# Query weights turned first and centred by VectorE, other contexts turned behind the first scores, and new places for the turned probabilities

**Profile.** The page is one execution under the profiler, slowest core; times in us unless marked ns, Lnnn a source line. Parts: engine busy times, 40 slices in busy tenths (PEclk is TensorE's granted clock), DMA queues, the critical chain, the costliest instruction groups (busy, mean ns, idle before and its releaser), DMA issues.

```text
span 642.5 us, 10415 instructions
## 1 busy us (share of the span) xinstructions
PE 632.0 (98%) x3690; PEld 550.4 (86%) x3690; DVE 462.6 (72%) x925; ACT 235.8 (37%) x500; POOL 274.5 (43%) x261
## 2 busy tenths in 40 slices
PE   7999989999999999999999999999999999999997
PEld 7688878888888888889888888898888888888886
DVE  3788797758876688767877688775896668575444
ACT  5745444323243423333242333434234332423221
POOL 2517476343632346233553336433553334423442
PEclk9999999999999999999999999999999999999999
DMA  7456653523325314233334232253240431243100
GB/s 205 100 183 187 183 149 65 198 72 102 67 35 197 108 67 98 73 129 107 93 71 166 70 137 66 34 199 97 76 99 29 171 108 41 59 121 112 65 2 33
DMA packets 112513, 67.04 MB, mean 104 GB/s; under 512 B 80982, under 2 KB 102255, under 8 KB 112463
## 3 DMA queue, kind: packets, MB, share of 16 engines
q1 hardware_dynamic: 111374, 65.61, 35.6%
q10 hardware_dynamic: 1088, 0.79, 0.4%
HBM read 55.66 MB, written 10.42 MB: 103 GB/s over the span
## 4 chain that ended last, share of the span: by engine, by line
PE 88%; DVE 3%; DMA 2%; issue 2%; POOL 2%; ACT 1%; SPq 1%; POOLq 0%; ACTq 0%; DVEq 0%
PE y_ps L397 9%; PE gate_ps L399 9%; PE up_ps L399 9%; PE y_ps L398 9%; PE gate_ps L398 9%; PE up_ps L398 9%; PE y_ps L399 9%; PE up_ps L397 9%; PE gate_ps L397 9%; PE f_ps L545 2%; POOL hidden L1358 1%; DMA cb<-c_rows 1%; PE f_ps L582 1%; DVE hs L1168 1%; PE f_ps L584 1%
## 5 line engine op out<-in xcount | busy, mean ns | idle before, releaser
L1358 POOL TENSOR_TENSOR hidden<-hidden,cb 128x512 f32<-128x512 f32 x128 | 193.0, 1509 | 281.3 <-DVE hidden L1162 237.7
L880 ACT ACTIVATE hidden<-gate_ps 128x512 f32<-128x512 f32 x136 | 81.3, 598 | 282.5 <-PE gate_ps L399 282.4
L1158 DVE SCALAR_TENSOR_TENSOR hidden<-hidden,gate_ps 128x512 f32<-128x512 f32 x136 | 92.7, 682 | 98.4 <-ACT hidden L880 98.3
L397 PE MATMUL y_ps<-W,hs 128*128 128x256 f32 x544 | 154.3, 284 | 2.3 <-DVE hs L1168 2.3
L398 PE MATMUL y_ps<-W,hs 128*128 128x256 f32 x544 | 151.5, 278 | 0.0
L399 PE MATMUL y_ps<-W,hs 128*128 128x256 f32 x544 | 151.2, 278 | 0.0
L1168 DVE TENSOR_TENSOR hs<-hidden,hs 128x512 fp32r<-128x512 f32 x136 | 102.3, 752 | 25.5 <-ACT hs L887 25.0
L397 PEld LDWEIGHTS y_ps<-W,hs 128*128 128x128 f32 x544 | 102.2, 188 | 9.4 <-issue 3.6
L397 PE MATMUL gate_ps<-xT,W 128*128 128x512 f32 x272 | 107.3, 394 | 0.0
L399 PE MATMUL gate_ps<-xT,W 128*128 128x512 f32 x272 | 107.1, 394 | 0.0
L399 PE MATMUL up_ps<-xT,W 128*128 128x512 f32 x272 | 106.9, 393 | 0.0
(11 more groups left out here) (164 smaller groups left out, 641.9 us busy)
## 6 DMA issues: line engine op xcount, KB each, us to landing
cb<-c_rows SPq DMA_DIRECT2D x64, 512.0 KB, 4.7
blocks<-in_x_dram SPq DMA_DIRECT2D x28, 128.0 KB, 2.9
xin<-in_x_dram SPq DMA_DIRECT2D x7, 512.0 KB, 4.0
t_rows<-blocks SPq DMA_DIRECT2D x28, 128.0 KB, 2.7
xs<-t_rows SPq DMA_DIRECT2D x7, 512.0 KB, 3.5
out_dram<-x SPq DMA_DIRECT2D x7, 512.0 KB, 5.6
p_rows<-blocks SPq DMA_DIRECT2D x28, 80.0 KB, 2.3
stage<-in_L_ffn_w_gate_dram SPq DMA_DIRECT2D x16, 128.0 KB, 2.6
```

The lines of the kernel that those rows point to most:

```text
L397: mm(ps, lh, rh, start=first and i == 0, stop=False)
L880: af(ew[:, i, :], gate_ps[:, i, :], ACT.Tanh, scale=0.5).then_inc(tanh_done, 1)
L1158: V_.scalar_tensor_tensor(out=ew[:, i, :], in0=ew[:, i, :], scalar=1.0, in1=gate_ps[:, i, :], op0=ALU.add, op1=ALU.mult).then_inc(silu_don ...
L1358: pg.tensor_tensor(h[:, i, :], ew[:, i, :], cb[:, pair % PLACES, (e - 1) % 2, :], ALU.mult) \
```

**Timings so far.**

| | before |
|---|---|
| median of 3 runs, us | 645.16 (644.83 to 646.23) |
| profiled execution, us | 644.59 |
| its span, us | 642.5 |
| TensorE (PE) busy | 632.0 us, 98% of the span |
| VectorE (DVE) busy | 462.6 us, 72% |
| GpSimd (POOL) busy | 274.5 us, 43% |
| ScalarE (ACT) busy | 235.8 us, 37% |
| granted TensorE clock | 1.00 |
| TensorE busy in 0 to 13 us | 9.48 us |
| TensorE busy in 13 to 30 us | 16.85 us |
| TensorE busy in 45 to 80 us | 33.91 us |
| TensorE busy in 80 to 320 us | 237.78 us |

**Computes.**

```python
x = x + xattn(layernorm(x), ctx, ctx, mask, Wq, bq, Wk, bk, Wv, bv)
x = x + moe(layernorm(x), gate_w, w_gate, w_up, w_down, sw_gate, sw_up, sw_down)

def xattn(query, key, value, mask, ...):
    q = query @ Wq + bq;  k = key @ Wk + bk;  v = value @ Wv + bv
    scores = where(mask, q @ k.T / sqrt(256), -inf)
    return softmax(scores) @ v

def moe(x, ...):
    scores = sigmoid(l2norm(x) @ l2norm(gate_w).T)     # 16 experts
    w = top 8 of scores, divided by their sum
    y_e = (silu(x @ w_gate[e]) * (x @ w_up[e])) @ w_down[e]
    return sum over e of w[e] * y_e + shared expert (sw_gate, sw_up, sw_down)
```

**Modification.** The query weights are loaded ahead of the key weights on ScalarE's queue, and turned as the first work of TensorE after the 17 (were 20) transposes that keep it busy; the write of the turned, centred weights passes from ScalarE to VectorE. The first chunk's x is loaded behind the context tails, both halves ahead of the biases and the mask. The first bias row is made behind the product of keys and query weights, and the other contexts are turned behind the first scores. ScalarE's and VectorE's orders follow, with the high part of stage 1 written after the turned probabilities. The sync engine loads the blocks of chunk 1's x one weight load earlier, and for chunk 1 stores and loads the probabilities one weight load earlier. In the tables the swap of the probabilities moves from 2.5 to 2, and the second half of ln2_std from 7.5 to 8.5.

```diff
--- before.py
+++ after.py
@@ -21,16 +21,16 @@
 
 PE_AT = dict(scores=(0, .5), attend=(5.5, 6), logits=(12,), turn_z=(12.5,), turn_c=(14.5,))
 ACT_AT = dict(exps=(1.5, 2), probs_hi=(5,), t2_hi=(11.5,), read_z=(12.5,), tanh_scores=(13,), combine_rows=(15,))
-DVE_AT = dict(maxes=(.5, 1.5), swap_p=(2.5,), sum_reciprocal=(3.5,), probs_lo=(5,), residual=(6, 6.5),
+DVE_AT = dict(maxes=(.5, 1.5), swap_p=(2,), sum_reciprocal=(3.5,), probs_lo=(5,), residual=(6, 6.5),
               ln2=(6.5, 7), ln2_scale=(8, 8.5), swap_x2=(8.5,), t2_lo=(11.5,), sum_logits=(13,), top_eight=(13.5,),
               weights=(13.5,))
-POOL_AT = dict(ln2_std=(7.5, 7.5), inverse_norm=(8.5,))
+POOL_AT = dict(ln2_std=(7.5, 8.5), inverse_norm=(8.5,))
 
 DVE_SOON = dict(ln1=(10, 10.5), swap_x=(15.5,))
 POOL_SOON = dict(add_bias=(12.5,), ln1_std=(11.5, 11.5))
 
 POOL_FIRST = dict(ln1_std=(.5, .5))
-WARM = 20
+WARM = 17
 
 
 def xattn_moe_kernel(nc, x, ctx, mask, Wq, bq, Wk, bk, Wv, bv, gate_w, w_gate, w_up, w_down,
@@ -322,16 +322,16 @@
 
             sp.sem_inc(stored, 16 * FREE)
             sp.dma_start(ctx_main[:, 0, :], ctx[0, 0:P, :]).then_inc(ctx0_loaded, 16)
-            sp.dma_start(xin[:, 0:2, :], x_rows[0][:, 0:2, :]).then_inc(x_half, 16)
             sp.wait_ge(tail_zeroed, 1)
             for b in range(B):
                 sp.dma_start(ctx_tail[PAD * b:PAD * b + TAIL, :], ctx[b, P:KEYS, :]).then_inc(ctx0_loaded, 16)
+            sp.dma_start(xin[:, 0:2, :], x_rows[0][:, 0:2, :]).then_inc(x_half, 16)
+            sp.dma_start(xin[:, 2:4, :], x_rows[0][:, 2:4, :]).then_inc(x_loaded, 16)
             sp.dma_start(bk_col[:], bk.rearrange("(k p) -> p k", p=P), allow_slow_non_contiguous=True) \
                 .then_inc(bk_loaded, 16)
             sp.dma_start(bq_col[:], bq.rearrange("(k p) -> p k", p=P), allow_slow_non_contiguous=True) \
                 .then_inc(bq_loaded, 16)
             sp.dma_start(mask_in[:], mask.rearrange("(t p) k -> p t k", p=P)).then_inc(mask_loaded, 16)
-            sp.dma_start(xin[:, 2:4, :], x_rows[0][:, 2:4, :]).then_inc(x_loaded, 16)
             sp.dma_start(ctx_main[:, 1:B, :], ctx[1:B, 0:P, :].rearrange("b p d -> p b d")).then_inc(ctx1_loaded, 16)
             sp.dma_start(bv_row[:], bv.partition_broadcast(1)).then_inc(bv_loaded, 16)
             sp.dma_start(wv_in, Wv.rearrange("(k p) e -> p k e", p=P)).then_inc(wv_loaded, 16)
@@ -339,8 +339,8 @@
             for e in range(STAGES):
                 load_stage(e)
             load_stage(STAGES)
+            load_x_blocks(1)
             load_stage(STAGES + 1)
-            load_x_blocks(1)
             move_v_tails()
             load_x(1)
             load_stage(STAGES + 2)
@@ -353,10 +353,10 @@
             load_stage(EARLY + 3)
             spread(0, PLACES)
             load_stage(EARLY + 4)
+            store_probs(1)
             load_stage(EARLY + 5)
-            store_probs(1)
+            load_probs(1)
             load_stage(EARLY + 6)
-            load_probs(1)
             spread(0, PLACES + 1)
             for e in range(EARLY + 7, NE):
                 load_stage(e)
@@ -451,6 +451,7 @@
 
             def keys_by_wq_first():
                 pe.wait_ge(wqT_read, 1)
+                pe.wait_ge(kt_read, 2)
                 for k in range(KD):
                     for m in range(KD):
                         ins = mm(gate_ps[:, 1, k * KEYS:(k + 1) * KEYS], wqT[:, m, k * P:(k + 1) * P],
@@ -654,17 +655,17 @@
 
             pe.sem_inc(down_done, FREE)
             keep_warm()
+            turn_wq()
             turn_ctx_first()
             turn_x_first(0)
             keys_first()
-            turn_wq()
-            bias_row_first()
             turn_x_first(1)
             keys_by_wq_first()
+            bias_row_first()
+            scores(0, 0)
+            scores(0, 1)
             turn_ctx_rest(0)
             turn_ctx_rest(1)
-            scores(0, 0)
-            scores(0, 1)
             value_tails()
             values(0, y_ps[:, 0, 0:D])
             turn_p_first(0)
@@ -717,8 +718,8 @@
             af = nc.scalar.activation
 
             def load_weights():
+                act.dma_start(wq_in, Wq.rearrange("(k p) e -> p k e", p=P)).then_inc(wq_loaded, 16)
                 act.dma_start(wk_in, Wk.rearrange("(k p) e -> p k e", p=P)).then_inc(wk_loaded, 16)
-                act.dma_start(wq_in, Wq.rearrange("(k p) e -> p k e", p=P)).then_inc(wq_loaded, 16)
 
             def read_ctx_first():
                 act.wait_ge(ctx_turned, 1)
@@ -734,14 +735,6 @@
                 act.wait_ge(ctx_turned, 2 + k)
                 af(ctxT[:, k, 1:B, 0:P], (up_ps, gate_ps)[k][:, 0, 0:(B - 1) * P].rearrange("p (b c) -> p b c", c=P),
                    ACT.Copy).then_inc(ctxT_read, 1)
-
-            def write_wqT():
-
-                act.wait_ge(wq_turned, 1)
-                act.wait_ge(wq_mean, 1)
-                for m in range(KD):
-                    ins = af(wqT[:, m, :], gate_ps[:, 0, m * D:(m + 1) * D], ACT.Identity, bias=wq_sum[:, KD + m:KD + m + 1])
-                ins.then_inc(wqT_read, 1)
 
             def write_keep(t0, t1):
                 act.wait_ge(mask_loaded, 16)
@@ -907,24 +900,23 @@
             read_t1_first(0)
             read_keys_first()
             write_keep(0, 2)
-            write_wqT()
+            read_t1_first(1)
+            read_a_first()
+            bias_row_first()
             read_ctx_tails()
-            bias_row_first()
             router_norms()
-            read_a_first()
-            read_t1_first(1)
             write_keep(2, 4)
+            split_hi(0)
+            exps(0, 0)
+            exps(0, 1)
             read_ctx_rest(0)
             read_ctx_rest(1)
-            split_hi(0)
-            split_hi(1)
-            exps(0, 0)
-            exps(0, 1)
             vt_hi_first()
             write_v_hi(0, y_ps[:, 0, 0:D])
             probs_hi_first(0)
             probs_hi_first(1)
             write_vt_hi()
+            split_hi(1)
             read_keys_rest(0)
             read_keys_rest(1)
             split_hi(2)
@@ -985,6 +977,14 @@
                 dve.wait_ge(wq_summed, 1)
                 V_.tensor_scalar(wq_sum[:, KD:2 * KD], wq_sum[:, 0:KD], -1.0 / D, None, ALU.mult).then_inc(wq_mean, 1)
 
+            def write_wqT():
+
+                dve.wait_ge(wq_mean, 1)
+                for m in range(KD):
+                    ins = V_.tensor_scalar(wqT[:, m, :], gate_ps[:, 0, m * D:(m + 1) * D], wq_sum[:, KD + m:KD + m + 1],
+                                           None, ALU.add)
+                ins.then_inc(wqT_read, 1)
+
             def vt_lo_first():
                 dve.wait_ge(vt0_split, 1)
                 dve.wait_ge(v_hi, 1)
@@ -1214,13 +1214,14 @@
             for s_ in (silu_done, prod_done, h_lo):
                 dve.sem_inc(s_, FREE)
             dve.sem_inc(y_added, FREE)
+            mean_wq()
+            write_wqT()
             ln1(0, 0)
             spread_bq()
-            mean_wq()
             ln1(0, 1)
             add_bias_first(0)
+            mask_and_max(0, 0)
             add_bias_first(1)
-            mask_and_max(0, 0)
             mask_and_max(0, 1)
             vt_lo_first()
             write_v_lo(0, y_ps[:, 0, 0:D])
```

**Outcome.** New time over old: 0.9956, so close to no change.

| | before | after |
|---|---|---|
| median of 9 runs, us | 645.16 (644.20 to 646.62) | 642.17 (641.38 to 643.85) |
| ratio to before, 95% interval | | 0.9956 (0.9942 to 0.9969) |
| profiled execution, us; its span | 644.59; 642.5 | 641.38; 639.6 |
| TensorE (PE) busy | 632.0 us | 631.5 us |
| VectorE (DVE) busy | 462.6 us | 467.9 us |

The account below looks back on a forecast made before the run. Two stretches carry the sum: the opening's serial TensorE chain, and the first experts hiding the next chunk's attention, where TensorE waits. 1.0 + 1.1 + 0.6 = 2.7 us takes 645.2 to 642.5 us, range 640.9 to 644.6.

Parts of the forecast that it names:

- The opening: TensorE's serial chain to the first scores: query weights turned before the keys are made, net 1.3 us, 1.0 after take-back.
- the bias row's matmuls behind the fold: Opening: the bias row's two matmuls leave the interval before the fold and stand after it, giving 0.45 us back.
- the key projection: Opening: the context tails are issued one transfer earlier, saving about 0.3 us.
- The take-back of 0.3 us: Opening: stage 4 loads later and ScalarE splits it right ahead of the logits' token copies; 0.3 us taken back.
- The probabilities: First experts hiding the next chunk's attention: storing and loading probabilities one weight load earlier removes TensorE's 1.1 us wait.
- The variance step: Same stretch: GpSimd's second variance step moved behind an expert's multiply saves about 0.6 of 2.3 us of hidden-activation waits.
- The forecast's rival: Late stage-4 load slips the logits 2 us, GpSimd's bunched steps add 2 us: 646.5 us; slower given 0.08.

**Why the total was right and the opening's share of it wrong.**

The forecast was 642.5 us: 1.0 us from the reordered opening, 1.1 us from storing and loading the next chunk's turned probabilities one weight load earlier, and 0.6 us from moving GpSimd's second variance step behind an expert's multiply. The kernel took 642.17 us. The opening gave nothing and the expert steps gave all of it: with the expert-step parts put alone into the kernel before, it took 641.86 us (ratio 0.9954), and the whole change on the same chip 642.12 us (0.9947). The main cause of the gain is that TensorE no longer idles in chunk 0's expert steps: 1.09 us less idle from 45 to 80 us and 1.81 us less from 80 to 320 us, together the 2.9 us by which the profiled span shrank.

**The opening, forecast at 1.0 us (1.3 less 0.3): wrong.** That turning the query weights first shortens the chain up to the scores was right: the product of keys and query weights started at 9.72 instead of 11.78 us. The step that failed is that the sum ended at the scores and took the lead as kept from there on. VectorE's second bias add now met GpSimd's split of the first weight stage and took 1.82 us instead of 0.48. The exponentials and the context copies behind it came late, TensorE waited 1.3 us for the copies, and the first expert matmul started at 32.69, against 32.48 before. With GpSimd's split held until the adds were made, and nothing else altered, the add took 0.47 us and the first expert matmul started at 31.09. That is 1.6 us earlier than in the changed kernel and 1.39 us earlier than before the change, so the lead of 1.3 us in the sum was right in size, and the overlap took it. Smaller terms were rough: the bias row's matmuls behind the fold are four, not two, and took 0.52 us where 0.45 had been put, and the key projection started 0.62 us earlier (7.51 against 8.13) where 0.3 had been put.

The Trainium skill states the rule, in "SBUF — State Buffer", section "Who interferes with whom": VectorE and GpSimd share one pair of SBUF ports under an exclusive lock, and a VectorE instruction with two SBUF inputs contends with a GpSimd instruction that reads SBUF. The traces agree: the add, with both inputs in SBUF, went from 0.48 to 1.82 us, and the instructions that scale the scores, with one of their two tensors in PSUM, took 0.66 to 0.67 us with or without the split beside them.

**The take-back of 0.3 us inside the 1.0, for a weight stage that lands later: right as an event, without a cost.** ScalarE idled 0.90 us until that stage had landed, and split it at 29.01 instead of 27.88. The logits then began at 31.77, 0.12 us later than before, but the chain was 0.13 us late already when the first attention began (22.69 against 22.56). In the kernel with GpSimd's split held, the logits began at 30.26, the whole 1.5 us earlier.

**The probabilities, forecast at 1.1 us: right.** The wait is gone, and ScalarE reads them at 65.33 instead of 68.00. Moved alone, they gave 644.40 us against 645.42 us measured beside them, 1.0 us, and a ratio of 0.9975, which is 1.6 us. One trace did not tell what that wait is worth, as it changes from one execution to the next: in the kernel with the variance step alone, whose program is the same up to 80 us, it was 2.5 us. In the kernel with the reordered opening alone it was 2.0 us, another of 1.2 us followed, and TensorE ran at half clock from 74 to 80 us; that kernel took 648.02 us (1.0031). Of 47 executions of the kernel before, timed beside the others, eight had a mean granted clock of 0.997 or less and were the slowest on their chips; of 15 of the changed kernel none had.

**The variance step, forecast at 0.6 us: right in kind, too small.** The waits for hidden activations fell from 2.3 to 0.6 us, 1.7 us in all. The term was the delay of one multiply of GpSimd by the second variance step. The traces with and without the step moved, both with the probabilities moved, show that delay at 1.2 us, and 1.0 us more that the sum did not have: with its work earlier by that delay, VectorE's second scaling of the next chunk no longer ran beside GpSimd's next multiply (0.73 us instead of 1.71), and the low part of the hidden activation that TensorE waited for stood behind it in VectorE's order. Yet alone, the step changed the time by nothing (645.38 against 645.42 us, ratio 0.9996, interval 0.9976 to 1.0015); its profiled execution has the longer wait for the probabilities and over 3 us at half clock after it. Why none of the 1.7 us showed is not settled by that one trace. On top of the moved probabilities the step was worth about 1.4 us (ratio 0.9954 against 0.9975, measured on two chips).

**The forecast's rival,** 646.5 us by a slip of the logits and by GpSimd's bunched steps, did not come about: the logits slipped 0.12 us, and GpSimd's next multiply was not late (85.45 against 86.49 before).

That the total came out right was luck in this: it rests on two errors that nearly cancel, 1.0 us too much for the opening and 1.1 us too little for the variance step.

**What to carry to other kernels.**

A shortened chain has gained nothing until it is followed to the next stretch where TensorE is never idle: look at which instruction of another engine now runs beside which. In this kernel, an fp32 add of VectorE with both inputs in SBUF that started just after a long GpSimd instruction cost the whole lead; one wait on GpSimd brought the first expert matmul forward by 1.6 us in the trace, and the median by 0.7 us, within the intervals. When TensorE has two waits near each other, remove both before judging either: here each alone gave 1.0 us and nothing by the medians, and both together gave 3.2 us (641.86 against 645.03 us), as the one that stays differs between executions and can cost clock.

**What the runs showed of the hardware.**

- A 128x308 fp32 add of VectorE with two SBUF inputs took 0.48 us alone and 1.82 us when it started 0.32 us into a 1.81 us GpSimd subtraction; it ended 0.33 us after that one. A pair of 128x256 scalings with one tensor input each took 0.73 us when clear of GpSimd's multiplies, and 1.71 and 1.72 us beside them, so the effect is not bound to two tensor inputs.
- TensorE's granted clock fell from 1.00 to 0.50 (2.4 to 1.2 GHz) within the second of two idle times, of 2.0 and 1.2 us with 1.2 us of work between them, and in another kernel within a microsecond after one of 2.5 us; it did not fall after one of 1.1 us or, in the profiled execution of a third kernel, after one of 2.1 us.
- The same instructions gave different waits: with programs that are the same up to 80 us, the turned probabilities could be read at 68.00 us in one execution and at 69.22 us in another, where the sync engine's issue of one load before them took 1.94 us instead of 0.57.
- The last two stores of 256 KB landed in 2.1 us in seven profiles, and in 3.4 us in one. That is as much as the differences studied here, so the time of the last matmul was the better measure of the opening.
